# Attention block on eight cores: squares of Q and K in steps of VectorE without an addition of P

**Trace summary.** One profiled execution on the slowest core, in us unless ns is written; L12 is line 12 of the kernel. 1 busy time (PEld: TensorE's weight loads), 2 busy tenths in 40 slices (PEclk: granted clock), 3 DMA queues, 4 the chain that ended last, 5 costly groups with the idle time before them and its releaser, 6 DMA issues.

```text
span 1243.1 us, 36814 instructions; the slowest of 8 cores (1232.8 to 1243.1 us)
## 1 busy us (share of the span) xinstructions
PE 1098.0 (88%) x14514; PEld 541.1 (44%) x14514; DVE 791.2 (64%) x1224; ACT 1130.4 (91%) x1216; POOL 145.1 (12%) x131
## 2 busy tenths in 40 slices
PE   1888999999999999999999999987899989988863
PEld 1565455445555544544554555431343323332331
DVE  6874776676776677777677677633454555654565
ACT  3677999999999999999999999999999999999953
POOL 3750000000000000000000000002221104213200
PEclk9998999999999999999999999999999999999986
DMA  8743003100300300400220000007402125235101
GB/s 236 237 127 94 3 11 78 38 11 12 104 11 12 104 3 12 104 11 11 33 82 11 12 11 11 12 2 161 96 10 80 53 87 161 78 130 161 44 35 68
DMA packets 50577, 79.53 MB, mean 64 GB/s; under 512 B 30444, under 2 KB 30700, under 8 KB 47336
## 3 DMA queue, kind: packets, MB, share of 16 engines
q0 software_dynamic: 14496, 49.30, 14.3%
q1 hardware_dynamic: 35624, 27.77, 8.3%
q10 hardware_dynamic: 288, 0.10, 0.0%
HBM read 64.71 MB, written 21.35 MB: 69 GB/s over the span
## 4 chain that ended last, share of the span: by engine, by line
PE 67%; ACT 14%; issue 11%; DVE 5%; DMA 2%; POOL 1%; DVEq 0%; ACTq 0%; SPq 0%; POOLq 0%
PE banks_ps L1443 18%; PE banks_ps L1468 13%; ACT PT_sb L1220 13%; PE banks_ps L1294 11%; PE banks_ps L1307 9%; PE banks_ps L1417 7%; PE banks_ps L1480 4%; DMA PT_sb<-x 2%; DVE kT_sb L800 1%; ACT xhq_sb L1127 1%; PE banks_ps L1425 1%; PE banks_ps L1520 1%; PE banks_ps L1445 1%; DVE zacc_sb L820 1%; DVE pvs_sb L848 1%
## 5 line engine op out<-in xcount | busy, mean ns | idle before, releaser
L1220 ACT ACTIVATE PT_sb<-banks_ps,negB_sb 128x1024 bf16<-128x1024 f32 x1024 | 1046.1, 1143 | 36.4 <-PE banks_ps L1445 34.5
L1468 PE MATMUL banks_ps<-PT_sb,v_sb 128*64 128x512 bf16 (+1 forms) x2476 | 313.8, 382 | 5.9 <-DVE pvs_sb L848 5.9
L841 DVE TENSOR_TENSOR attnT_sb<-attnT_sb,PT_sb 128x1024 f32<-128x1024 f32 x210 | 255.3, 1215 | 0.5
L1443 PE MATMUL banks_ps<-qT_sb,kT_sb 64*128 64x512 bf16 x768 | 231.1, 381 | 24.5 <-ACT PT_sb L1220 23.0
L1445 PE MATMUL banks_ps<-qT_sb,kT_sb 64*128 64x512 bf16 x768 | 232.6, 383 | 0.0
L1294 PE MATMUL banks_ps<-xhq_sb,wq_sb 128*64 128x256 bf16 (+1 forms) x2880 | 204.7, 285 | 14.8 <-DVE kT_sb L800 10.3
L1294 PEld LDWEIGHTS banks_ps<-xhq_sb,wq_sb 128*64 128x64 bf16 x2880 | 146.7, 110 | 99.2 <-issue 92.0
L1307 PE MATMUL banks_ps<-wq_sb,xhq_sb 128*64 128x128 bf16 x4096 | 135.9, 221 | 10.7 <-DVE v_sb L798 4.6
L1307 PEld LDWEIGHTS banks_ps<-wq_sb,xhq_sb 128*64 128x64 bf16 x4096 | 119.3, 110 | 56.1 <-issue 55.3
L1468 PEld LDWEIGHTS banks_ps<-PT_sb,v_sb 128*64 128x64 bf16 (+1 forms) x2476 | 104.1, 105 | 62.8 <-issue 36.5
L1443 PEld LDWEIGHTS banks_ps<-qT_sb,kT_sb 64*128 64x128 bf16 x768 | 44.2, 93 | 186.7 <-issue 186.4
(11 more groups left out here) (136 smaller groups left out, 892.5 us busy)
## 6 DMA issues: line engine op xcount, KB each, us to landing
PT_sb<-x SPq DMA_DIRECT2D x32, 512.0 KB, 6.6
xhq_sb<-x POOLq DMA_DIRECT2D x16, 512.0 KB, 6.1
zb_sb<-rd SPq DMA_DIRECT2D x62, 128.0 KB, 3.0
wq_sb<-wqkv POOLq DMA_DIRECT2D x24, 256.0 KB, 6.8
kv<-kT_sb POOLq DMA_DIRECT2D x6, 1024.0 KB, 10.1
kv<-v_sb POOLq DMA_DIRECT2D x6, 1024.0 KB, 12.5
kT_sb<-kv POOLq DMA_DIRECT2D x6, 1024.0 KB, 6.3
v_sb<-kv POOLq DMA_DIRECT2D x6, 1024.0 KB, 9.1
```

Source lines behind the costliest of these rows:

```text
L841: v.tensor_tensor(added_sums(it), added_sums(it), exps(i), op=ALU.add).then_inc(v_acc)
L1220: s.activation(out=PT_sb[:, (i % 16) * 1024:(i % 16) * 1024 + 1024], in_=score_ps[:, (i % 3) * 1024:(i % 3) * 1024 + 1024], func=AF.Exp, b ...
L1443: t.matmul(score_ps[:, o:o + 512], kT_sb[0:64, k0:k0 + 128], q[0:64, :], start=True, stop=True)
L1468: ins = t.matmul(pv_ps[c:c + w, :], v_sb[:, vc + c:vc + c + w], PT_sb[:, o:o + 512], start=a, stop=b, skip_group_check=True)
```

**Starting point.**

| | us |
|---|---|
| median of 3 runs | 1242.69 (1242.33 to 1245.92) |
| the profiled execution | 1244.65 |
| its span, slowest core | 1243.1 (cores: 1232.8 to 1243.1) |
| PE busy | 1098.0 (88%) |
| ACT busy | 1130.4 (91%) |
| DVE busy | 791.2 (64%) |
| POOL busy | 145.1 (12%) |
| one addition of P on DVE (L841) | 1.22 |
| squares of Q on DVE (L733, then L740) | 0.96 and 0.42 |
| a step of a K unit on PE, scores to scores | about 1.97 |

**Task.**

```python
h = layernorm(x) * gamma + beta
qkv = h @ w_qkv + b_qkv                       # x: [4, 4096, 1024], 16 heads of 64
scores = einsum('bhqd,bhkd->bhqk', q, k) / 8
out = softmax(scores) @ v                     # then joined over the heads
x = layernorm(x + (x + out @ w_out + b_out))
x = layernorm(x + ffn(x))                     # 1024 -> 64 -> 64*16 (relu) -> 64 -> 1024
```

**Patch.**

`squares(p, ci)` is called in fixed steps (21, 23 and 37 of a pair) instead of right behind the last evacuation of Q (step 9), of the first half of K (19) and of the second half (29). The fifth addition of a run moves from its step 5 to its step 6, so that steps 5 and 7 of a run have none. The bounds' units move from steps 12, 22, 33 and 35 of a pair to 23, 26, 39 and 42, with K and V units taking the steps that come free. `negB` stands 5 steps behind a bound's last unit instead of 6, so in step 47 of a pair instead of 41.

```diff
-ADD_AT = {1: 1, 2: 2, 3: 3, 4: 4, 5: 5, 9: 6, 10: 7, 11: 8, 12: 9, 13: 10, 14: 11}
+ADD_AT = {1: 1, 2: 2, 3: 3, 4: 4, 6: 5, 9: 6, 10: 7, 11: 8, 12: 9, 13: 10, 14: 11}
...
+SQUARES_AT = {RUN + 5: 0, RUN + 7: 1, 2 * RUN + 5: 2}
...
-        order += q + k[:2] + b[:1] + k[2:10] + b[1:2] + k[10:] + v[:2] + b[2:3] + v[2:3] + b[3:] + v[3:]
+        order += (q + k[:12] + b[:1] + k[12:13] + b[1:2] + k[13:] + v[:8] + b[2:3]
+                  + v[8:9] + b[3:] + v[9:])
...
                         elif kind == "K":
...
-                            if n in (7, 15):
-                                squares(p, (n + 1) // 8)
                         else:
...
-                            if n == 7:
-                                squares(p, 0)
...
                         elif u:
                             read_tail(u)
+                        if D < BUSY and D % DSTEPS in SQUARES_AT:
+                            squares(D // DSTEPS + 1, SQUARES_AT[D % DSTEPS])
                         if D < BUSY and D % RUN in ADD_AT:
                             accumulate(D // RUN, ADD_AT[D % RUN])
...
-                        if D - 6 in MAXIMA:
-                            negB(MAXIMA[D - 6])
+                        if D - 5 in MAXIMA:
+                            negB(MAXIMA[D - 5])
```

**After the run.** The kernel now needs 1.0% more time.

| | before | changed |
|---|---|---|
| median, us | 1244.18 (1242.33 to 1245.92) | 1256.76 (1254.77 to 1258.56) |
| ratio, 95% interval | | 1.0101 (1.0077 to 1.0125) |
| span of the slowest core, us | 1243.1 | 1255.0 |
| granted TensorE clock, that core | 0.977 | 0.964 |
| PE / ACT / DVE busy, us | 1098.0 / 1130.4 / 791.2 | 1109.3 / 1129.7 / 789.4 |

The kernel became 12.6 us slower.

A forecast was written before the change was run, and what follows sets the result against it. The prediction took TensorE to set the pace in the shared steps, with ScalarE close behind. Its sum was 1242.7 - 11 (waits gained) + 19.5 (lost at pairs' ends) = 1251 us, range 1245 to 1258.

The forecast's parts named there:

- the main cause: At a pair's end: negB, written in step 47 behind evacuation and finish, delays the next pair's first exponential to near 309.4.
- The size of the wait: TensorE at each of seven pairs' ends: 2.8 us lost waiting for the first exponential, 19.5 us, repaid by no later slack.
- The gain: Squares in new steps without an addition behind them: of TensorE's 14.9 us of waits for late evacuations, 11 us gained.
- other operations keep their durations: Rest of the kernel: the other operations keep their count and durations, so the sum has no further term.

**Why the prediction was right, and which term it missed.**

**The direction and the main cause.** The forecast was slower, 1251 us in a range of 1245 to 1258, and 1256.8 us was measured. It named the cause: negB, the bias that all exponentials of a pair of heads need, would be written in the last step before them, behind that step's evacuation and the two operations that normalise the run before (`finish`), and the first exponential would wait. That is shown. In the changed kernel ScalarE waited 3.0 us for negB at each of seven pairs, 20.9 us in all. With only this one instruction put ahead of the step's other work the kernel took 1234.8 us, 22 us less than as changed and 8.5 less than before. With only this one instruction made late in the kernel before, it took 1273.2 us, 30 us more.

**The size of the wait.** The forecast was 2.8 us of lost TensorE time at a pair, from the distance between the old start of the first exponential and the end of VectorE's last step before it, and that no later slack repays it. Measured: TensorE stood idle for 2.83 us, 7 x 2.83 = 19.8 us where 19.5 was forecast. With negB late in the kernel before, the run of 512 queries at a pair's end took 2.9 us more at full clock, so nothing repaid it.

**The gain.** The forecast was that squares without an addition of P behind them end 21 waits of TensorE for a late evacuation, 14.9 us, of which 11 return. The waits ended. A pair with the wait for negB and the full clock took 102.5 us, before 101.8; without the 2.83 us the rest fell by some 2.1 us a pair, 15 us for seven. With negB put first, 8.5 us of gain and some 6 us for the 0.9 us that TensorE still waited at a pair make the same 15. So some 4 us more came back than forecast. The reason given is shown for one square of three: moving the addition away from it, in the kernel before, took 0.6 us off each pair (1238.8 us for 1243.1). For the two others it is not: with negB first and the addition put back behind both, 7.9 us of waits came back and only 1.5 us of time, as the unit of TensorE behind the late evacuation there is a short one of the bound, where TensorE otherwise waited for ScalarE. Nor do short units make such waits free everywhere: with them moved behind all three squares in the kernel before, it took 1240.8 us, only 2.3 less. How the 15 us divide between the squares, the new places of the bounds' units and the smaller waits for VectorE that fell with them (from 5.6 us to 1.0) stays open.

**The step that missed.** The sum had nothing for TensorE's clock: it said that other operations keep their durations. The granted clock fell from 1.00 to 0.50 for some 3 us behind the gap of 2.83 us, at 28 of 48 pairs' ends (the first six on each of eight cores), and each time cost 1.4 us more; on the slowest core it fell at five of these six and at the seventh, so some 8 us there. Sum as it was: -15 + 20 + 8 = 13 us; measured 12.6. The forecast of +8 came from -11 + 19.5, so two terms were off, the gain by 4 us and the clock by 8, in opposite directions. That the time still fell into the range is in part luck: with a gain of 11 us, as forecast, the same sum gives some 1260 us, above the range of 1245 to 1258.

The Trainium skill, "TensorE: Matmul & The Clock Gate", section "HAM oscillation — how this bites in real kernels", describes a kernel in which each idle wait of TensorE puts it back to the lower clock, and the work behind the wait starts there. This case's traces agree for a part of the gaps: 0.50 behind 28 of 48 gaps of 2.83 us, and 1.00 behind the other 20 and behind 48 gaps of 1.63 us. The same page, section "What's actually happening", says that the moments at which the activity is judged are not tied to the start of the kernel. That equal gaps may therefore fare differently is an inference; the 28 of 48 fit it, but no run here varied it by itself.

**What to carry to other kernels.**

Ask of every small result that is moved later in one engine's order what stands ahead of it there, and which instruction of another engine needs it first: here 0.15 us of work, placed behind 1.6 us of work that nobody waited for yet, cost 22 us. A wait of the engine that sets the pace should be priced twice, once for its idle time and once for the clock behind it; whether the second is due is seen in the granted clock by stretch, core by core. And the length of a wait does not say what its removal is worth: 5.2 us of waits less ahead of full units gave 4.3 us, while 7.9 us more ahead of short units cost 1.5 us, as they mostly took the place of waits for ScalarE.

**What was unexpected of the hardware.**

A gap of 2.83 us in TensorE's work was followed by half clock (1.2 GHz) for some 3 us in 28 of 48 cases and by full clock in the others, on cores of the same execution with the same instructions. At the same places gaps of 0.9 and 1.63 us never were, in 48 cases each. That does not make short gaps safe: in the kernel before, core 4, behind the seventh pair, three gaps of 0.85 us within 5 us had half clock behind them.

```profile
826.18 0.37 PE L1443 MATMUL banks_ps<-qT_sb,kT_sb 64*128 64x512 bf16 x1 [0.85 <-ACT PT_sb L1220]
```

```profile
822.00:824.00 2.00, 1.16 (x8) 0.28 (x8) 0.00 (x0) 2.00 (x4) 0.00 (x0) 1.00 0.00 0
824.00:826.00 2.00, 1.16 (x8) 0.28 (x8) 0.00 (x0) 2.00 (x4) 0.00 (x0) 1.00 0.00 0
826.00:828.00 2.00, 1.82 (x16) 0.61 (x20) 0.00 (x0) 2.00 (x4) 0.00 (x0) 0.62 0.00 0
828.00:830.00 2.00, 2.00 (x20) 0.46 (x12) 0.91 (x3) 1.05 (x2) 0.00 (x0) 0.53 0.00 0
```

The time is that of the slowest core, so the cores with most such cases tend to set it: in one execution of the changed kernel, from the end of the second run to just behind the end of the seventh pair, the core with one case in the first six pairs took 682.7 us and the one with five 688.1.
